# Splitting a normalization on ACT into two parts, at two places of its step and one step earlier

## The chip, the cores and the metric

The kernel runs on one core of a Trainium2 chip. The metric is device time in microseconds (us) of one execution; the figures given are medians of several runs. Five engines work side by side: PE (matmul), DVE (vector), ACT (scalar activations), POOL (elementwise) and SP (here it issues every DMA). Each engine executes its own instructions strictly in program order and waits on semaphores where another engine's result is needed.

## The reference, cut to what matters

The input is x, 32 images of 192 channels by 56 x 56 pixels, float32. Two residual blocks follow each other:

```python
x = x + attention(gn(x))   # gn: GroupNorm, 32 groups of 6 channels, no weights
x = x + conv(gn(x))        # 5x5 depthwise Gaussian after an integer shift
# gn: (v - mean) / sqrt(var + 1e-5) over the group
# attention: per 7x7 window, 12 heads of 16; q,k,v = w_qkv . gn(x)
#   softmax(q k^T / 4 + bias) v, then w_proj and b_proj
```

The change touches how gn(x) of the first block is made, and nothing of what is computed.

## The kernel before, in words

**Precision.** Matrix operands are float16 pairs: a high part and the rest, so that three float16 matmuls stand for one float32 matmul. The high part is made by ACT, the rest ("lo") by DVE or POOL as full value minus high part.

**Steps.** An image has 64 windows, worked in 32 pairs. All engines run a loop over images, and inside it 32 unrolled steps p = 0 to 31, one per pair. The work is software pipelined by hand: in step p an engine does stage after stage for different pairs, in the fixed order in which its `body` function lists them. That order and the semaphores decide everything; nothing is planned at run time. This text calls the time from one max-transposing matmul (L604, `turn`) to the next a step.

**One pair, in the order of its stages.** PE `scores` (L586, L594) writes the logits; DVE `maximum` (L1030) reduces them; PE `turn` (L604) transposes the maxima; ACT `shift_hi` (L832, tile mov) and DVE `shift_lo` (L1036, mov) split them; PE `shifted` (L613, L620) writes transposed logits minus maximum; ACT `exp` (L827, prob) follows one step later; DVE `prob_hi` (L1045), POOL `prob_lo` (L1201); PE `attend` (L637); DVE `normalize` (L1050, L1055, tile osb); ACT `out_hi` (L840), POOL `out_lo` (L1207); PE `turn_out` (L647) transposes the output into pX, which lies in the bank pO that `attend` writes; ACT `turned_out` (L848, tile om) copies it away. `attend` waits until the copy of the pair before is done, and `project` (L658 to L662) waits for the copies of the four pairs of a window row.

**Chunks.** The image has four chunks of eight pairs. For chunk c, ACT `norm` (L760 to L786) makes gn(x) in four calls s = 0 to 3, one per step: s = 0 and 1 for the first 128 channels of two window rows (from xm), s = 2 and 3 for the last 64 (from xt). Each call is two activations over the same source at L784: one writes the full value in float32 (xnf, two slots, by s % 2) and one the high part in float16 (xnh or xnt). After s = 0 and 1, POOL `norm_lo` (L1179 to L1185) makes xnl in the next step; after s = 2 and 3, DVE `tail_lo` (L988 to L994) makes the low half of xnt, also in the next step, between `shift_lo` and `v_lo` (L1022). `norm_step` (L285 to L290) sets the steps for all three engines: 2 to 5, 10 to 13, 18 to 21 and 26 to 29.

**Who needs it.** PE `qk` (L537 to L551) runs in six steps per chunk, k = 0 to 5; for the chunk normalized in steps 2 to 5 these are steps 6 to 11, and so on, so that steps 2, 3, 10, 11, 18, 19, 26 and 27 have the last two `qk` calls of the chunk before. ACT `qk_hi` (L788 to L811: one activation for k = 0 and 1, two for k = 2 to 5) and DVE `qk_lo` (L996, in the next step) split their result. PE `values` (L553) runs in odd steps; its split is ACT `v_hi` (L819) and DVE `v_lo` (L1022) in the next step. `project` runs in even steps (two calls in step 2, none in step 4).

**The second block.** In steps 10 to 28 the image before goes through `blur`, two matmul stages around the split z (ACT L883, DVE L1132); the split of its input is xc (ACT L891, POOL L1231). In steps 13 to 28 PE has both stages in each step; the second waits for DVE's z.

**ACT's order in a step** (L865 to L899): `exp`, `out_hi`, `v_hi`, `project_out` (L852), `shift_hi`, z, xc, `norm`, `qk_hi`, `turned_out`. **DVE's order** (L1081 on): `maximum`, `qk_lo`, `prob_hi`, the blur result, `normalize`, `shift_lo`, `tail_lo`, `v_lo`, z, statistics (L1139 to L1156). **PE's** (L684 on): `attend`, `scores`, `turn`, first blur stage, `qk`, `turn_out`, `shifted`, second blur stage, `values`, `project`, small group sums (L531, L533).

Of the kernel before, what the change touches and what calls it, by code (L numbers as in the profile page):

```python
# [31 lines left out]
ACT = mybir.ActivationFunctionType  # L32
# [12 lines left out]
PPC = PAIRS // NCH  # L45
# [92 lines left out]
def build(nc, x, w_in, b_out, table, rel, offset, cf, ch, scratch, out):  # L138
    images = x.shape[0]
    ctx = ExitStack()  # L140
    with ctx:
# [12 lines left out]
        xnh = sb("xnh", [128, 2 * CHUNK], F16)  # L154
# [92 lines left out]
        def nth(name, i, k):  # L247


            return i.base * PER[name] + (i.shift * PER[name] + k)  # L250

        def due(name, i, k):

            first = i.base if isinstance(i.base, int) else 1
            return (first + i.shift) * PER[name] + k > 0
# [17 lines left out]
        def wmajor(ap):  # L273
            return ap.rearrange("p (wx yi xi) -> p wx yi xi", yi=WS, wx=NWX)
# [9 lines left out]

        def norm_step(p, att, nxt):  # L285

            for lo, shift, c, on in ((2, 0, 2, att), (10, 0, 3, att), (18, 1, 0, nxt), (26, 1, 1, nxt)):
                if on and lo <= p < lo + 4:
                    return shift, c, p - lo
            return None  # L290
# [462 lines left out]
        def _(act):  # L753
# [3 lines left out]
            act.activation(tapv, tapv, ACT.Exp, scale=-1.0 / (2 * SIGMA ** 2)).then_inc(S["setup_act"], 1)  # L757
            act.wait_ge(S["setup"], SET_ALL)

            def norm(i, c, s):  # L760

                row, tail = 2 * c + s % 2, s // 2
                act.wait_ge(S["gn1_pool"], nth("gn1_pool", i, 2))

                done = PPC // 2 * (c - 1) - (0 if s % 2 else 2)
                if due("v_pe", i, done):
                    act.wait_ge(S["v_pe"], nth("v_pe", i, done))
                if due("qk_pe", i, 6 * (c - 1)):
                    act.wait_ge(S["qk_pe"], nth("qk_pe", i, 6 * (c - 1)))

                if tail:
                    act.wait_ge(S["xnl_p"], nth("xnl_p", i, 2 * c + s - 1))
                elif due("xtl_d", i, 2 * c + s - 1):
                    act.wait_ge(S["xtl_d"], nth("xtl_d", i, 2 * c + s - 1))
                t = slice(ROW * (row % 4), ROW * (row % 4) + ROW)
                if tail:
                    h, u = 64 * (row // 4), slice(ROW * (row % 4), ROW * (row % 4) + ROW)
                    src, g = windows(xt[h:h + 64, par(i), u]), slice(h, h + 64)
                    hi, full = xnt[0:64, t], xnf[0:64, s % 2, :]
                else:  # L780
                    src, g = windows(xm[:, par(i), ROW * row:ROW * row + ROW]), slice(0, 128)
                    hi, full = xnh[:, t], xnf[:, s % 2, :]
                for o in (full, hi):
                    a = act.activation(wmajor(o), src, ACT.Identity, bias=gbias[g, tail:tail + 1],  # L784
                                       scale=grs[0][g, tail:tail + 1])
                a.then_inc(S["xnh_a"], 1)  # L786

            def qk_hi(i, c, g):  # L788
                act.wait_ge(S["qk_pe"], nth("qk_pe", i, 6 * c + g + 1))
# [75 lines left out]
            def body(i, prev, att, nxt):  # L865
                for p in range(PAIRS):
# [6 lines left out]
                        v_hi(i + v[0], v[1])  # L873
                    for n, row, tail in before(proj_step, p, prev, att, nxt):
                        project_out(i + n, row, tail)
                    if att:
                        shift_hi(i, p)
                    b = blur_step(p, 13, prev)
# [7 lines left out]
                    if b is not None:  # L886
# [2 lines left out]
                        if b >= 2:  # L889
                            act.wait_ge(S["c1_pe"], nth("c1_pe", i - 1, b - 1))  # L890
                        act.copy(xc[:, b % 2, 0, :], xcf[0:SX, b % 2, :]).then_inc(S["xch_a"], 1)  # L891
                    n = norm_step(p, att, nxt)
                    if n:
                        norm(i + n[0], n[1], n[2])
                    q = qk_step(p, att, nxt)
                    if q:
                        qk_hi(i + q[0], q[1], q[2])
                    for n, q in at(p, 3, prev, att, nxt):
                        turned_out(i + n, q)  # L899

            bodies(act, body)

# [378 lines left out]
```

## Time and profile before

| what | value |
|---|---|
| median of 3 runs | 6182.63 us (6164.22 to 6187.85) |
| the profiled execution: its own time | 6163.97 us |
| its span, first to last instruction | 6162.2 us |
| busy: PE, DVE, ACT, POOL | 88%, 69%, 62%, 58% of the span |
| images, steps per image | 32, 32 |

The profiled execution is 0.3% under the median. Its span leaves 1.8 us of its time outside. Busy shares say little here: each engine waits in some steps and is full in others, so the profile is read step by step in the timeline, beside the view of the waits, which sums idle time by the instruction that waited and the one that released it.

### The profile page before, as it was taken

How to read it: one execution, taken by the hardware profiler on the slowest of the kernel's cores; microseconds unless marked ns; L12 is line 12 of the kernel's file. 1: busy time of each engine (PE TensorE's matmuls, PEld its weight loads, DVE VectorE, ACT ScalarE, POOL GpSimd, SP SyncE). 2: the span in 40 equal slices, each digit the busy share in tenths (PEclk: the TensorE clock that was granted, in tenths of full speed). 3: DMA queues.
4: the chain of work that ended last, by engine and by line, in shares of the span. 5: the costliest groups of instructions: out<-in, count | busy, mean ns of one | idle time of the engine just before them, and what ended most of it. 6: DMA issues, size and time to landing. Idle time of an engine off the chain costs nothing. (4 is left out here: it accounts for less than half of the span.)

```text
span 6162.2 us, 258882 instructions
## 1 busy us (share of the span) xinstructions
PE 5409.0 (88%) x97992; PEld 4490.2 (73%) x97992; DVE 4255.1 (69%) x9682; ACT 3790.8 (62%) x8451; POOL 3580.1 (58%) x3940
## 2 busy tenths in 40 slices
PE   5888889988898888889888898888898889899896
PEld 3777777777777777777777777777777777777775
DVE  3776667777777767777767777767777766677763
ACT  1666666666666666666666666666666666666662
POOL 0565556665556655566655566655566655566654
PEclk9999999999999999999999999999999998999996
DMA  2555655555655555655555655555655555555553
GB/s 61 123 130 138 138 134 120 129 134 136 139 134 117 135 135 132 141 132 118 137 134 133 143 127 122 137 133 136 137 128 127 134 137 134 134 123 127 133 118 72
DMA packets 1352972, 790.32 MB, mean 128 GB/s; under 512 B 1187528, under 2 KB 1237128, under 8 KB 1344008
## 3 DMA queue, kind: packets, MB, share of 16 engines
q1 hardware_dynamic: 1351816, 774.03, 55.1%
q8 instruction: 832, 13.63, 1.0%
q14 instruction: 324, 2.65, 0.1%
HBM read 157.09 MB, written 154.14 MB: 51 GB/s over the span
## 5 line engine op out<-in xcount | busy, mean ns | idle before, releaser
L1207 POOL TENSOR_TENSOR o<-osb,o 128x192 f16<-128x192 f32 x1024 | 624.5, 610 | 1768.8 <-ACT o L840 1754.1
L1201 POOL TENSOR_TENSOR probl<-prob,probh 98x588 f16<-98x588 f32 x1024 | 1332.5, 1301 | 298.1 <-DVE probh L1045 183.8
L637 PE MATMUL pO<-vv,probh 98*49 98x34 f16 x24576 | 1023.2, 225 | 103.9 <-ACT om L848 85.6
L637 PEld LDWEIGHTS pO<-vv,probh 98*49 98x49 f16 x24576 | 872.6, 122 | 313.1 <-issue 251.7
L832 ACT ACTIVATE mov<-pT 12x98 f16<-12x98 f32 x1024 | 248.1, 242 | 1329.6 <-PE pT L604 1329.5
L637 PE MATMUL pO<-vv,probl 98*49 98x34 f16 x12288 | 995.2, 228 | 54.5 <-issue 54.5
L637 PEld LDWEIGHTS pO<-vv,probl 98*49 98x49 f16 x12288 | 778.0, 122 | 58.4 <-issue 58.3
L1030 DVE TENSOR_REDUCE mx<-pS 128x12 f32<-128x588 f32 x1024 | 777.2, 759 | 34.1 <-issue 15.9
L620 PE MATMUL pT<-qst,kst 96*98 96x49 f16 x12288 | 760.4, 208 | 11.5 <-issue 11.4
L827 ACT ACTIVATE prob<-pT 98x588 f32<-98x588 f32 x1024 | 672.3, 657 | 105.8 <-PE pT L620 97.2
L620 PEld LDWEIGHTS pT<-qst,kst 96*98 96x98 f16 x12288 | 696.5, 133 | 13.8 <-issue 13.6
L1045 DVE CAST probh<-prob 98x588 f16<-98x588 f32 x1024 | 531.4, 519 | 203.9 <-ACT prob L827 191.0
L586 PE MATMUL pS<-biasT,addb 128*64 128x294 f16 x4096 | 619.2, 312 | 18.4 <-DMA kst<-mix 17.3
L594 PEld LDWEIGHTS pS<-kst,qst 96*64 96x64 f16 x12288 | 589.2, 118 | 30.0
L594 PE MATMUL pS<-kst,qst 96*64 96x98 f16 x12288 | 610.9, 214 | 0.0
L1050 DVE RECIPROCAL rden<-pO 128x12 f32<-128x12 f32 x1024 | 233.3, 228 | 521.2 <-PE pO L637 516.4
L613 PE MATMUL pT<-mov,biasT 128*98 128x98 f16 x6144 | 479.0, 218 | 32.0 <-DVE mov L1036 29.0
L1036 DVE SCALAR_TENSOR_TENSOR mov<-pT,mov 12x98 f16<-12x98 f32 x1024 | 257.4, 251 | 354.0 <-ACT mov L832 338.7
L1004 DVE SCALAR_TENSOR_TENSOR mix<-pQ,cst,mix 128x392 f16<-128x392 f32 (+1 forms) x512 | 320.8, 627 | 242.7 <-ACT mix L810 239.0
L1231 POOL TENSOR_TENSOR xc<-xcf,xc 114x336 f16<-114x336 f32 x512 | 447.4, 874 | 69.3 <-ACT xc L891 30.2
L613 PEld LDWEIGHTS pT<-mov,biasT 128*98 128x98 f16 x6144 | 398.5, 133 | 73.4 <-ACT mov L832 45.3
L1242 POOL TENSOR_TENSOR xcf<-xr,coef 114x336 f32<-114x336 f32 x512 | 384.6, 751 | 105.7 <-DVE coef L1123 57.0
(190 smaller groups left out, 16140.3 us busy)
## 6 DMA issues: line engine op xcount, KB each, us to landing
kst<-kh SPq DMA_DIRECT2D x1536, 98.0 KB, 2.2
qst<-qh SPq DMA_DIRECT2D x1536, 49.0 KB, 2.3
qst<-mix SPq DMA_DIRECT2D x768, 98.0 KB, 2.9
kst<-mix SPq DMA_DIRECT2D x768, 98.0 KB, 2.2
vv<-cv SPq DMA_DIRECT2D x1024, 73.5 KB
xr<-x_scratch SPq DMA_DIRECT2D x32, 2352.0 KB, 12.3
out<-xr SPq DMA_DIRECT2D x256, 294.0 KB
x_scratch<-xm SPq DMA_DIRECT2D x256, 196.0 KB, 3.3
```

Source lines behind the costliest of these rows:

```text
L586: pe.matmul(pS[half, bank, 0:HB], addb[:, half], biasT[:, HB * bank:HB * bank + HB], start=True, stop=False, skip_group_check=True)
L594: mm = pe.matmul(o, qst[:, c % 2, t:t + 64], kst[:, c % 2, hp, PW * w:PW * w + PW], start=False, stop=True, skip_group_check=True)
L613: pe.matmul(pT[0:98, bank, at:at + PW], biasT[:, PW * hp:PW * hp + PW], mov[:, :], start=(hp % 3 == 0), stop=False, skip_group_check=True)
L620: mm = pe.matmul(pT[0:98, bank, a:a + NT], kst[:, c % 2, hp, PW * w:PW * w + PW], qst[:, c % 2, t:t + NT], start=False, stop=True, skip_gr ...
L637: mm = pe.matmul(pO[64 * win:64 * win + NT, OW * hp:OW * hp + OW], b[0:98, p % 2, PW * hp + NT * win:PW * hp + NT * win + NT], vv[:, g % 2 ...
L827: act.activation(banked(prob[0:98, p % 2, :]), pT[0:98, :, 0:HB], ACT.Exp).then_inc(S["exp_a"], 1)
L1030: dve.tensor_reduce(mx[:, :].rearrange("p (b h) -> p b h", b=2), src, AX.X, ALU.max).then_inc(S["max_d"], 1)
L1045: dve.tensor_copy(probh[0:98, p % 2, :], prob[0:98, p % 2, :]).then_inc(S["ph_d"], 1)
L1201: pool.tensor_tensor(probl[0:98, p % 2, :], prob[0:98, p % 2, :], probh[0:98, p % 2, :], ALU.subtract).then_inc(S["pl_p"], 1)
L1207: pool.tensor_tensor(o16[:, p % 2, C:2 * C], osb[:, p % 2, :], o16[:, p % 2, 0:C], ALU.subtract).then_inc(S["ol_p"], 1)
L1231: pool.tensor_tensor(xc[:, b % 2, 1, :], xcf[0:SX, b % 2, :], xc[:, b % 2, 0, :], ALU.subtract).then_inc(S["xcl_p"], 1)
L1242: pool.tensor_tensor(v, src, spread(coef[:, cols], HW), ALU.mult).then_inc(S["xcf_p"], 1)
```

## The change

`norm` gets a last argument and issues one of its two activations per call. ACT's body calls it twice per step: for the full value right before `shift_hi`, with all the waits, and for the high part at the end of the step, behind `turned_out`. `norm_step` starts each chunk one step earlier, at 1, 9, 17 and 25, and with it `norm_lo` on POOL and `tail_lo` on DVE. No instruction is added or removed.

```diff
-            for lo, shift, c, on in ((2, 0, 2, att), (10, 0, 3, att), (18, 1, 0, nxt), (26, 1, 1, nxt)):
+            for lo, shift, c, on in ((1, 0, 2, att), (9, 0, 3, att), (17, 1, 0, nxt), (25, 1, 1, nxt)):
...
-            def norm(i, c, s):
+            def norm(i, c, s, hi):
...
-                act.wait_ge(S["gn1_pool"], nth("gn1_pool", i, 2))
...
+                if not hi:
+                    act.wait_ge(S["gn1_pool"], nth("gn1_pool", i, 2))
...
+                    if tail:
+                        act.wait_ge(S["xnl_p"], nth("xnl_p", i, 2 * c + s - 1))
+                    elif due("xtl_d", i, 2 * c + s - 1):
+                        act.wait_ge(S["xtl_d"], nth("xtl_d", i, 2 * c + s - 1))
...
-                for o in (full, hi):
-                    a = act.activation(wmajor(o), src, ACT.Identity, bias=gbias[g, tail:tail + 1],
-                                       scale=grs[0][g, tail:tail + 1])
-                a.then_inc(S["xnh_a"], 1)
+                a = act.activation(wmajor(o), src, ACT.Identity, bias=gbias[g, tail:tail + 1],
+                                   scale=grs[0][g, tail:tail + 1])
+                if hi:
+                    a.then_inc(S["xnh_a"], 1)
...
+                    n, q = norm_step(p, att, nxt), qk_step(p, att, nxt)
+                    if n:
+                        norm(i + n[0], n[1], n[2], False)
                     if att:
                         shift_hi(i, p)
...
-                    n = norm_step(p, att, nxt)
-                    if n:
-                        norm(i + n[0], n[1], n[2])
-                    q = qk_step(p, att, nxt)
                     if q:
                         qk_hi(i + q[0], q[1], q[2])
-                    for n, q in at(p, 3, prev, att, nxt):
-                        turned_out(i + n, q)
+                    for m, o in at(p, 3, prev, att, nxt):
+                        turned_out(i + m, o)
+                    if n:
+                        norm(i + n[0], n[1], n[2], True)
```

## Rows read from the trace of the kernel before

Times in the timeline rows are the start and the length in us, both from the start of the span. Image 20 stands for all: its steps 18 to 22 start at 3941.03, 3948.08, 3954.11, 3959.22 and 3964.63.

**Rows 1.** The page, part 1: busy time and share of each engine

```profile
PE 5409.0 (88%) x97992; PEld 4490.2 (73%) x97992; DVE 4255.1 (69%) x9682; ACT 3790.8 (62%) x8451; POOL 3580.1 (58%) x3940
```

**Rows 2.** Waits: engine, line, releaser: us in total, times, longest us

```profile
POOL o L1207 <- ACT o L840: 1754.1, 837, 8.2
ACT mov L832 <- PE pT L604: 1329.5, 1023, 7.6
...
PE pV L658 <- ACT om L848: 194.4, 125, 1.8
...
PE pQ L505 <- DVE xnt L993: 146.3, 128, 7.4
...
PE pO L637 <- ACT om L848: 85.6, 141, 1.2
```

**Rows 3.** Timeline of ACT, image 20, step 18, and the start of step 20

```profile
3941.34 0.24 ACT L832 ACTIVATE mov<-pT 12x98 f16<-12x98 f32 x1 [1.21 <-PE pT L604]
...
3942.62 0.75 ACT L784 ACTIVATE xnf<-xm,gbias,grs 128x392 f32 x1
3943.28 0.73 ACT L784 ACTIVATE xnh<-xm,gbias,grs 128x392 f16 x1
3943.91 0.57 ACT L807 ACTIVATE mix<-pQ,cst 128x392 f16<-128x392 f32 x1
...
3945.11 0.41 ACT L848 ACTIVATE om<-pO 128x294 f16<-128x294 f16 x1
...
3954.42 0.24 ACT L832 ACTIVATE mov<-pT 12x98 f16<-12x98 f32 x1 [0.64 <-PE pT L604]
```

**Rows 4.** Timeline of PE, image 20, step 18

```profile
3942.27 0.33 PE L550 MATMUL pQ<-xnt,wtl 128*128 128x392 f16 x1
...
3943.84 0.21 PE L507 MATMUL pM<-amat,z 112*112 112x112 f16 x1
3945.67 0.33 PE L658 MATMUL pV<-om,wmh 128*128 128x392 f16 x1 [1.61 <-ACT om L848]
```

**Rows 5.** Timeline of PE, image 20, steps 21 and 22

```profile
3961.71 0.26 PE L505 MATMUL pM<-amat,z 112*112 112x112 f16 x1 [0.52 <-DVE z L1132]
...
3966.55 0.33 PE L505 MATMUL pQ<-xnh,wmh 128*128 128x392 f16 x1 [1.18 <-DVE xnt L993]
```

**Rows 6.** Timeline of PE, image 20, steps 3 to 5

```profile
3855.31 0.26 PE L637 MATMUL pO<-vv,probh 98*49 98x34 f16 x4 [0.71 <-ACT om L848]
...
3859.21 0.26 PE L637 MATMUL pO<-vv,probh 98*49 98x34 f16 x4 [0.45 <-ACT om L848]
...
3862.34 0.71 PE L613 MATMUL pT<-mov,biasT 128*98 128x98 f16 x6 [0.24 <-DVE mov L1036]
```

**Rows 7.** Timeline of PE, image 20, step 12

```profile
3908.37 0.34 PE L647 MATMUL pO<-identh,o 128*128 128x128 f16 x3 [1.21 <-DVE osb L1055]
...
3909.56 0.33 PE L658 MATMUL pV<-om,wmh 128*128 128x392 f16 x1
```

**Rows 8.** Timeline of DVE, image 20: step 12, step 20, step 21

```profile
3908.63 0.56 DVE L1022 SCALAR_TENSOR_TENSOR cv<-pV,cv 98x384 f16<-98x384 f32 x1
...
3955.22 0.56 DVE L1022 SCALAR_TENSOR_TENSOR cv<-pV,cv 98x384 f16<-98x384 f32 x1
3955.69 0.50 DVE L1132 SCALAR_TENSOR_TENSOR z<-pM,z 112x336 f16<-112x336 f32 x1
...
3959.99 1.13 DVE L993 TENSOR_TENSOR xnt<-xnf,xnt 64x392 f16<-64x392 f32 x1
```

**Rows 9.** Source line L993, DVE: ns min/median/max of all

```profile
L993 DVE TENSOR_TENSOR xnt<-xnf,xnt x256: 548/659/1146, 105.4 to 5972.9; 64x392 f16<-64x392 f32 x128
```

**Rows 10.** Timeline of POOL, image 20, step 20

```profile
3954.40 1.30 POOL L1201 TENSOR_TENSOR probl<-prob,probh 98x588 f16<-98x588 f32 x1 [0.16 <-POOL o L1207]
```

**Rows 11.** Windows, image 20, step 26: length, busy by engine, then clock, DMA share, GB/s

```profile
3990.10:3991.70 1.60, 0.10 (x2) 0.09 (x2) 0.61 (x1) 1.56 (x4) 0.00 (x0) 1.00 0.46 93
3991.70:3995.10 3.40, 3.40 (x63) 2.63 (x64) 2.21 (x6) 1.46 (x4) 2.29 (x3) 0.71 0.49 108
```

More of the change, by code:

```diff
@@ L758, in _ @@
             act.wait_ge(S["setup"], SET_ALL)
-            def norm(i, c, s):
+            def norm(i, c, s, hi):
                 row, tail = 2 * c + s % 2, s // 2
-                act.wait_ge(S["gn1_pool"], nth("gn1_pool", i, 2))
[L765 to L774, printed above, removed]
+                if not hi:
+                    act.wait_ge(S["gn1_pool"], nth("gn1_pool", i, 2))
+                    done = PPC // 2 * (c - 1) - (0 if s % 2 else 2)
+                    if due("v_pe", i, done):
+                        act.wait_ge(S["v_pe"], nth("v_pe", i, done))
+                    if due("qk_pe", i, 6 * (c - 1)):
+                        act.wait_ge(S["qk_pe"], nth("qk_pe", i, 6 * (c - 1)))
+                    if tail:
+                        act.wait_ge(S["xnl_p"], nth("xnl_p", i, 2 * c + s - 1))
+                    elif due("xtl_d", i, 2 * c + s - 1):
+                        act.wait_ge(S["xtl_d"], nth("xtl_d", i, 2 * c + s - 1))
                 t = slice(ROW * (row % 4), ROW * (row % 4) + ROW)
@@ L778, in norm @@
                     src, g = windows(xt[h:h + 64, par(i), u]), slice(h, h + 64)
-                    hi, full = xnt[0:64, t], xnf[0:64, s % 2, :]
+                    o = xnt[0:64, t] if hi else xnf[0:64, s % 2, :]
                 else:
                     src, g = windows(xm[:, par(i), ROW * row:ROW * row + ROW]), slice(0, 128)
-                    hi, full = xnh[:, t], xnf[:, s % 2, :]
-                for o in (full, hi):
-                    a = act.activation(wmajor(o), src, ACT.Identity, bias=gbias[g, tail:tail + 1],
-                                       scale=grs[0][g, tail:tail + 1])
-                a.then_inc(S["xnh_a"], 1)
+                    o = xnh[:, t] if hi else xnf[:, s % 2, :]
+                a = act.activation(wmajor(o), src, ACT.Identity, bias=gbias[g, tail:tail + 1],
+                                   scale=grs[0][g, tail:tail + 1])
+                if hi:
+                    a.then_inc(S["xnh_a"], 1)
             def qk_hi(i, c, g):
```

## The prediction

> **What bounds the kernel now.** I read the page's busy shares first: PE 88% [rows 1]. A share is a mean over 32 unlike steps, so the next view is the waits, for what holds PE up, and then the timeline of one image, for where. Three waits of PE matter, and all end on the normalization: `project` and `attend` on ACT's copy om (194.4 and 85.6 us), `qk` on the low half xnt (146.3 us) [rows 2]. Together 426.3 us, 13.3 us per image.
>
> The timeline of step 18 shows the first [rows 3, 4]. PE's last blur matmul ends at 3944.05 (3943.84 + 0.21) and `project` starts at 3945.67. It waits for om, which ACT reaches only at 3945.11: the two norm activations (3942.62 to 3943.91 before mix begins, 1.29 us) and mix come first. Steps 2, 10, 18 and 26 are alike; 125 waits for 128 such steps. The second is in step 22: `qk` waits 1.18 us for `tail_lo` [rows 5], 128 times, in steps 6, 14, 22, 30. The third is `attend` after the next norm step, 0.71 and 0.45 us [rows 6].
>
> ACT is not short of time. It waits 1329.5 us for PE's `turn` in front of mov [rows 2], 1.21 us in step 18 and 0.64 us in step 20 [rows 3].
>
> **The change, part by part.** No work is added. The pair costs 1.29 to 1.40 us of ACT before and after (0.75 + 0.73, overlapping where they stand together) [rows 3].
>
> *One step earlier.* `tail_lo` for s = 3 runs in steps 5, 13, 21, 29, so xnt is ready before `qk`. This takes the 146.3 us: 4.6 us per image, all of it, since the other things `qk` needs, xnh and xnl, are older still. `norm_lo` moves past one round of POOL's `out_lo`, `prob_lo` and `add_residual`; POOL waits 1754.1 us for ACT [rows 2], so I cost it at nothing. If that cover were gone, ACT's s = 2 call would stand in front of mov waiting for xnl, with `shift_hi` and all of `shifted` behind it. gn1 statistics are made in step 15, two steps ahead of the new step 17. No DMA is issued by these calls, and SP's queue passes nothing.
>
> *om before the high part.* In step 18 mix can start at 3942.62 instead of 3943.91, just after `qk` ends (3942.27 + 0.33) [rows 3, 4]: om and `project` come 1.29 us earlier. Step 26 is the same. In step 2 there is no blur ahead of mix, which then meets the end of `qk` some 0.4 us after the place of the norm (an estimate from the five `qk` matmuls' 0.83 us), so 0.9. In step 10 I take 0: DVE is late next there; in step 12 PE already stands 1.21 us waiting for osb [rows 7], with DVE full of statistics. Sum 3.5 us per image (bounds 0 and the whole 194.4 / 32 = 6.1; the timeline is nearest to the value taken).
>
> *`attend` behind it.* With om ahead of the high part these waits vanish in steps 20 and 28, at their mean of 85.6 / 141 = 0.61 us each [rows 2]. In step 4 the 0.71 us is eaten because ACT's mov comes late (below), but the 0.45 in step 5 goes [rows 6]. In step 12 I take 0, for DVE. Sum 1.6 us (bounds 0 and 85.6 / 32 = 2.7).
>
> *The full value before mov.* It needs 0.70 us net (0.75 less overlap), and the high part at the end of the step before 0.66. Step 17 had no norm, so ACT has 1.36 us more to do before mov of step 18, against 1.21 us idle: 0.15 late. After that the work from mov to mov is what it was, and mov is late by what a step gets shorter less the idle time there was: 0.6 to 0.7 less 0.64, some 0.1 us, in step 20 [rows 3]. With blur and `qk` ahead of it `shifted` can't start before 3942.60, 1.26 us after mov [rows 3, 4], and can bear that. So nothing is lost there. Without blur, ACT idles some 0.6 us for `qk` where the norm used to fill the time, and mov of step 4 keeps its old place: that is why the 0.71 is eaten.
>
> *`tail_lo` for s = 2 in a new place.* It moves from steps 5, 13, 21, 29 to 4, 12, 20, 28. Even steps have `v_lo` behind it, and 20 and 28 also z, for which PE's second blur stage waits. Today z in step 20 starts at 3955.69, straight after `v_lo` at 3955.22 [rows 8], in time for PE. The odd step 21 shows the price: `tail_lo` took 1.13 us and PE waited 0.52 us for z, without `v_lo` between [rows 5, 8]. I take 1.0 us, between the median 0.659 and the maximum 1.146 us [rows 9], as POOL is at work there, plus 0.1 for the late mov: 1.1 us in each of 20 and 28, 2.2 per image. In step 12 `v_lo` would end at 3908.63 + 0.56 + 1.0 = 3910.19, and `project` there, which overwrites the same bank, starts at 3909.56 [rows 7, 8]: 0.6 us. In step 4 DVE is the next bound: statistics, `maximum` and osb move back, and `shifted` of step 5, which waits for DVE's mov already [rows 6], is late by most of the 1.0; I take 0.8. Sum of returns 3.6 us (bounds: 0, if DVE catches up everywhere, and 4 x 1.15 = 4.6).
>
> What a `tail_lo` costs beside POOL deserves a second look. The rows give 0.548 to 1.146 us for one shape [rows 9], and in step 20 POOL's 1.30 us `prob_lo` ends at 3955.70, just past the point where `tail_lo` would start [rows 10]. The Trainium skill, SBUF — State Buffer, section "SBUF: two separate sides", says that VectorE with two SBUF operands and GpSimd hold a shared port pair exclusively and the loser blocks for the whole instruction. By that rule the moved ones would all be near the maximum, 0.146 us more in each of 128, and the estimate of the time 19 us higher; the spread in the rows agrees with it.
>
> *Clock.* In step 26 PE was idle (0.10 busy of 1.60 us) at granted clock 1.00, and in the next 3.40 us the mean was 0.71, partly at the 1.2 GHz level [rows 11]; 3.40 x 0.29 is 1.0 us lost. Shorter stalls should bring some back: between 0 and 1.0 in each of 96 steps (2, 18, 26), less new falls after the stalls of 20 and 28. I take 27 us.
>
> **Sum.** Gains 4.6 + 3.5 + 1.6 = 9.7, returns 3.6, net 6.1 us per image, 195 us for 32; with the clock 222. From the profiled 6164 that is 5942. The profiled execution lies 0.3% (19 us) under the median, so **5961 us** against 6182.6, 3.6% faster.
>
> **The rivals.**
>
> *A, no cover for the full value (slower).* Its place is between `v_hi` or `project_out` and `shift_hi`. If ACT arrives there with no idle time left, each of 16 steps per image pays 0.70 us: 16 x 32 x 0.70 = 358 us, less 310 (gains) plus 115 (returns): +163, 6346 us. It decides once the mean loss per norm step is over 195 / 512 = 0.38 us. For it: only 0.64 us idle in step 20; against: 1.21 in step 18 [rows 3]. Chance 0.09.
>
> *B, the wait changes its name.* As in step 12 [rows 7], DVE becomes next late in every group; then only the 146 us of `qk` are gained, and 115 returned: 6152 us, no measurable change. For it: DVE at 69% [rows 1]; against: in step 18 PE's wait ends on om, right behind ACT [rows 3, 4]. Chance 0.11. That the split does nothing, om being held up by something other than the norm, gives the same sum; [rows 3] speaks against it.
>
> *C, the clock comes back and DVE has room.* Returns 0 to 1 us per image and all 96 us of the clock: 6183 - 310 + 16 - 96, about 5793. For it: the fall follows the stall directly [rows 11]; against: `z` in step 20. Chance 0.14.
>
> **How the numbers follow.** Forecast 0.66, with its own range 5880 to 6060 (returns at either bound, and a third of the `project` gain lost). A range of 5780 to 6130 takes in most of C and the way towards B; it leaves out A, half of B and the far end of C, about 2 in 10. A change under 0.5%, 31 us, can't be told from none. Faster: forecast, C and a little of B, 0.81; same 0.10; slower 0.09.
>
> **What would show it.** In the waits, PE `qk` <- xnt should be gone; `project` <- om should fall from 194 to about 85 us and `attend` <- om from 86 to about 40. New should be PE on z (L505, pM) in steps 20 and 28, about 1 us each, and on DVE's cv in step 12. ACT's idle time before mov should fall well below 1329, with `shifted` hardly later after `turn`. In step 18 om should directly follow mix, with xnh behind it. I am wrong if PE waits for mov in most norm steps (A), or if the three old waits are gone and the step lengths of 18, 19, 26 are not (B).

## The result and the profile after

The change makes the kernel 1.0% faster: 6120.26 us (6111.29 to 6131.22, 4 runs) against 6182.55 (6164.22 to 6187.85, 4 runs) of the kernel before, a ratio of 0.9905 with a 95% interval of 0.9878 to 0.9932. The forecast was 5961 us, 3.6%. The direction is right and the time lies inside the range; the gain is 62 us of the 222 forecast.

The page, part 1, of the kernel after, whose profiled execution took 6131.22 us with a span of 6129.4:

```profile
PE 5484.4 (89%) x97992; PEld 4569.7 (75%) x97992; DVE 4239.2 (69%) x9682; ACT 3806.8 (62%) x8451; POOL 3533.7 (58%) x3940
```

Against [rows 1] this splits the result in two. PE's time outside its busy time fell from 6162.2 - 5409.0 = 753.2 us to 6129.4 - 5484.4 = 645.0, by 108.2. Its busy time, for the same 97992 matmuls, rose by 75.4: they ran at the lower clock more often (the mean granted clock of the span went from 0.929 to 0.906). 108.2 less 75.4 is the 32.8 us between the two profiled spans. The forecast had 195 and a gain of 27 here.

The two profiled executions are not typical ones: the one before is the shortest of its four, 18 us under their median, and the one after the longest, 11 us over, so the spans show 33 of the 62 us. In the four executions after, the clock differs: 6131, 6125, 6116 and 6111 us had mean granted clocks of 0.906, 0.908, 0.911 and 0.912. So up to some 30 of the 75.4 us can belong to the choice of the executions; no second profile settles it.

The waits of the kernel after (engine, line, releaser: us in total, times, longest us). Behind L833 all lines have moved by one to seven against the kernel before; PE's have not.

```profile
ACT mov L833 <- PE pT L604: 1132.3, 812, 6.0
...
PE pS L586 <- DMA kst<-mix: 96.9, 49, 4.5
...
PE pV L658 <- ACT om L849: 75.8, 126, 0.9
...
PE pM L505 <- DVE z L1134: 71.8, 83, 1.1
PE pO L647 <- DVE osb L1057: 68.8, 77, 1.7
...
PE pS L586 <- DVE mx L1032: 49.1, 41, 1.7
...
PE pM L505 <- DVE xr L1114: 38.3, 75, 0.7
...
PE pQ L505 <- DVE xnt L995: 7.4, 1, 7.4
```

Of the three waits in [rows 2], `project` on om fell from 194.4 to 75.8 us, `attend` on om is gone, and of `qk` on xnt one wait of 7.4 us is left, as long as the longest before. Five other names stand there instead. Before, three of them read:

```profile
PE pO L647 <- DVE osb L1055: 36.4, 104, 1.4
...
PE pS L586 <- DMA kst<-mix: 17.3, 11, 4.5
...
PE pS L586 <- DVE mx L1030: 0.7, 2, 0.5
```

So the scores (pS) wait longer for a DMA and newly for the maximum, and `turn_out` waits longer for osb. The other two are the blur (pM) on z, 44.0 us before, and on xr, 10.4 us before.

Step 18 is the part that went as drawn. ACT, image 20 (start, length, both in us):

```profile
3928.69 0.60 ACT L808 ACTIVATE mix<-pQ,cst 128x392 f16<-128x392 f32 x1
...
3929.91 0.42 ACT L849 ACTIVATE om<-pO 128x294 f16<-128x294 f16 x1
3930.35 0.74 ACT L784 ACTIVATE xnh<-xm,gbias,grs 128x392 f16 x1
```

and PE, the same step:

```profile
3928.32 0.33 PE L550 MATMUL pQ<-xnt,wtl 128*128 128x392 f16 x1
...
3930.47 0.33 PE L658 MATMUL pV<-om,wmh 128*128 128x392 f16 x1 [0.36 <-ACT om L849]
```

Mix starts 0.04 us after `qk`'s last matmul ends, om follows it, the high part comes last, and `project` waits 0.36 us where it waited 1.61 [rows 3, 4].

What follows rests on a table worked out from the two traces, and from those of three experiments: the time from one `turn` to the next, and in it the time with neither matmul nor weight load on PE, as a mean over images 2 to 29. The last three columns have the time alone. Steps not shown differ between before and after by 0.6 us at most, but for 11 (5.60 to 4.90).

| step | before: time, idle | after: time, idle | e4 | e15 | e14 |
|---|---|---|---|---|---|
| 2 | 7.71, 1.73 | 6.17, 0.79 | 6.17 | 6.17 | 6.17 |
| 3 | 5.13, 0.67 | 4.42, 0 | 4.42 | 4.42 | 4.42 |
| 4 | 4.20, 0.63 | 6.11, 2.27 | 4.78 | 6.06 | 4.90 |
| 5 | 7.26, 0.42 | 7.85, 0.36 | 7.44 | 7.85 | 7.42 |
| 6 | 8.31, 1.15 | 6.41, 0.01 | 6.73 | 7.25 | 8.45 |
| 9 | 7.01, 0.58 | 6.77, 0.48 | 8.36 | 8.80 | 9.18 |
| 12 | 5.88, 0.61 | 8.41, 1.84 | 7.95 | 8.33 | 6.34 |
| 14 | 6.45, 0.70 | 5.33, 0.04 | 5.48 | 5.50 | 6.24 |
| 18 | 7.47, 1.57 | 5.80, 0.33 | 5.80 | 5.80 | 5.80 |
| 19 | 6.26, 0.52 | 5.29, 0 | 5.29 | 5.29 | 5.29 |
| 20 | 5.11, 0.10 | 7.03, 1.58 | 5.67 | 7.11 | 5.65 |
| 22 | 6.80, 1.15 | 5.69, 0.29 | 5.90 | 5.69 | 5.95 |
| 26 | 7.14, 1.47 | 5.80, 0.33 | 5.80 | 5.80 | 5.80 |
| 27 | 5.88, 0.21 | 5.29, 0 | 5.29 | 5.29 | 5.29 |
| 28 | 5.02, 0.09 | 6.47, 1.06 | 5.11 | 6.38 | 5.11 |
| 30 | 6.48, 1.62 | 7.66, 2.53 | 8.87 | 4.60 | 4.69 |
| 31 | 4.54, 0 | 6.08, 0 | 6.05 | 4.73 | 5.08 |
| all 32 | 186.26, 19.08 | 184.85, 15.67 | 183.32 | 182.87 | 179.61 |

Steps 2, 3, 6, 11, 14, 18, 19, 22, 26 and 27 gained 11.6 us per image. Steps 4, 5, 12, 20, 28, 30 and 31 gave 11.1 of it back. Four places have to be explained.

**Steps 20 and 28** are the forecast's own return. DVE, image 20, step 20 of the kernel after:

```profile
3939.77 1.01 DVE L995 TENSOR_TENSOR xnt<-xnf,xnt 64x392 f16<-64x392 f32 x1
3940.82 0.56 DVE L1024 SCALAR_TENSOR_TENSOR cv<-pV,cv 98x384 f16<-98x384 f32 x1
3941.29 0.50 DVE L1134 SCALAR_TENSOR_TENSOR z<-pM,z 112x336 f16<-112x336 f32 x1
```

and PE, the same step:

```profile
3939.18 0.23 PE L505 MATMUL pM<-amat,xc 114*112 114x112 f16 x1 [0.74 <-DVE xr L1114]
...
3941.84 0.26 PE L505 MATMUL pM<-amat,z 112*112 112x112 f16 x1 [0.88 <-DVE z L1134]
```

`tail_lo` stands ahead of `v_lo` and z, takes 1.01 us, and PE waits 0.88 us for z. The wait for xr, the blur result that DVE reads out of the same bank, is another matter: it isn't in the forecast. On the mean of images 2 to 29 step 20 has 0.87 us for z and 0.74 for xr, and step 28 has 0.91 and 0.19.

**Step 30** is the scores of the next image's first pair. They need chunk 0's q and k stacked by 36 DMAs, which SP issues one after the other. SP's issues of image 20 in the kernel before (start and time of the group's issuing in us, number of DMAs behind the x):

```profile
3988.56 3.38 SPq L431 DMA_DIRECT2D vv<-cv  x4
3992.06 8.44 SPq L419 DMA_DIRECT2D kst<-kh  x12
4000.77 2.11 SPq L492 DMA_DIRECT2D out<-xr  x2
4002.99 5.62 SPq L413 DMA_DIRECT2D qst<-mix  x6
4008.65 3.79 SPq L419 DMA_DIRECT2D kst<-mix  x6
```

and in the kernel after:

```profile
3972.41 3.38 SPq L431 DMA_DIRECT2D vv<-cv  x4
3975.91 8.12 SPq L419 DMA_DIRECT2D kst<-kh  x12
3984.30 1.22 SPq L492 DMA_DIRECT2D out<-xr  x2
3985.63 6.17 SPq L413 DMA_DIRECT2D qst<-mix  x6
3991.85 3.78 SPq L419 DMA_DIRECT2D kst<-mix  x6
```

with PE, image 20, step 30 of the kernel after:

```profile
3998.56 0.46 PE L586 MATMUL pS<-biasT,addb 128*64 128x294 f16 x2 [2.07 <-DMA kst<-mix]
```

From the first issue, which waits for DVE's `v_lo` of step 26, to the last it is 23.9 us before (4012.44 - 3988.56) and 23.2 after (3995.63 - 3972.41); over images 2 to 29 the means are 24.25 and 24.15, then 2.4 and 2.6 us until the scores. That chain did not shorten, while steps 26 to 29 did, from 22.26 to 21.78 us. Before, the scores waited 0.31 us for it on the mean, and 1.27 us of it were hidden behind the wait of `qk` for xnt in step 30; that cover is gone.

**Steps 4 and 12** are DVE's. In step 4, image 20, of the kernel before (`turn` at 3856.81) DVE starts the maximum here:

```profile
3859.30 0.77 DVE L1030 TENSOR_REDUCE mx<-pS 128x12 f32<-128x588 f32 x1
```

and in the kernel after (`turn` at 3841.80) DVE and PE have

```profile
3843.20 1.11 DVE L995 TENSOR_TENSOR xnt<-xnf,xnt 64x392 f16<-64x392 f32 x1
...
3845.97 0.77 DVE L1032 TENSOR_REDUCE mx<-pS 128x12 f32<-128x588 f32 x1
...
3846.79 0.46 PE L586 MATMUL pS<-biasT,addb 128*64 128x294 f16 x2 [1.42 <-DVE mx L1032]
```

The moved `tail_lo` stands ahead of the maximum, which starts 4.17 us behind `turn` where it started 2.49, and the scores, which overwrite what the maximum reads, wait for it. On the mean this is 1.31 us in step 4, in 28 of 28 images, and nothing before.

DVE, image 20, end of step 11 and step 12 of the kernel after:

```profile
3888.34 0.77 DVE L1032 TENSOR_REDUCE mx<-pS 128x12 f32<-128x588 f32 x1
3889.02 0.36 DVE L1064 BATCH_NORM_AGGREGATE gmv<-gst 128x2 f32<-128x48 f32 x1
3889.30 0.20 DVE L1065 BATCH_NORM_AGGREGATE gmv<-gst 128x2 f32<-128x24 f32 x1
3889.42 1.20 DVE L1006 SCALAR_TENSOR_TENSOR mix<-pQ,cst,mix 128x392 f16<-128x392 f32 x2
3890.66 0.64 DVE L1047 CAST probh<-prob 98x588 f16<-98x588 f32 x1
3891.33 0.23 DVE L1052 RECIPROCAL rden<-pO 128x12 f32<-128x12 f32 x1
3891.59 0.36 DVE L1057 TENSOR_TENSOR osb<-pO,rden 128x192 f32<-128x192 f32 x1
```

No gap from the maximum to osb. The order and the lengths are those of the kernel before, but the steps ahead are shorter, step 11 by 0.7 us on the mean, so that PE comes to `turn_out` earlier against this chain and waits 1.66 us for osb. In image 20 it was 1.21 us before [rows 7], which isn't typical: on the mean of images 2 to 29 it was 0.50 us, and it is 1.56 now. `turn` of step 12 doesn't wait; the time is lost behind it.

**The clock** falls behind these stalls. Windows of the kernel after, image 20: steps 30, 31, 4 and 5 (length, busy by engine in the order PE, PEld, DVE, ACT, POOL, then granted clock, DMA share, GB/s):

```profile
3992.36:3999.68 7.32, 5.16 (x88) 3.81 (x85) 3.60 (x9) 2.55 (x6) 3.91 (x4) 0.90 0.57 129
3999.68:4004.99 5.31, 5.31 (x91) 4.15 (x89) 2.33 (x6) 2.39 (x6) 1.08 (x2) 0.81 0.90 162
3841.80:3847.91 6.11, 3.67 (x78) 2.95 (x74) 5.31 (x14) 3.17 (x7) 2.77 (x4) 0.74 0.63 136
3847.91:3855.77 7.86, 7.47 (x95) 6.94 (x94) 2.62 (x7) 2.06 (x5) 2.77 (x3) 0.50 0.96 289
```

Step 31 has no idle time at all and takes 5.31 us at 0.81 where it took 4.35 at 1.00 before. Step 5, at the 1.2 GHz level throughout, follows the idle time of step 4. A fall of the granted clock begins in step 4 in 28 of 28 images (14 before), in step 12 in 24 (8), in step 30 in 24 (4); in steps 2 and 18 none begins any more (14 and 18 before).

### The profile page after: what moved, and what is told of

Same layout as the page of the kernel before. It is cut to its first block and busy times, and to the rows that moved or that the text cites. A ratio compares the mean times of both kernels' runs of the same rounds, so it can differ in the third digit from the quotient of the medians.

```text
span 6129.4 us, 258882 instructions
## 1 busy us (share of the span) xinstructions
PE 5484.4 (89%) x97992; PEld 4569.7 (75%) x97992; DVE 4239.2 (69%) x9682; ACT 3806.8 (62%) x8451; POOL 3533.7 (58%) x3940
## 5 line engine op out<-in xcount | busy, mean ns | idle before, releaser
L1209 POOL TENSOR_TENSOR o<-osb,o 128x192 f16<-128x192 f32 x1024 | 579.5, 566 | 1622.2 <-ACT o L841 1610.5
L833 ACT ACTIVATE mov<-pT 12x98 f16<-12x98 f32 x1024 | 245.9, 240 | 1134.2 <-PE pT L604 1132.3
L586 PE MATMUL pS<-biasT,addb 128*64 128x294 f16 x4096 | 641.4, 321 | 146.3 <-DMA kst<-mix 96.9
L594 PEld LDWEIGHTS pS<-kst,qst 96*64 96x64 f16 x12288 | 610.0, 122 | 35.3
L594 PE MATMUL pS<-kst,qst 96*64 96x98 f16 x12288 | 632.6, 218 | 0.0
L1233 POOL TENSOR_TENSOR xc<-xcf,xc 114x336 f16<-114x336 f32 x512 | 434.3, 848 | 69.3 <-ACT xc L895 30.2
L849 ACT ACTIVATE om<-pO 128x294 f16<-128x294 f16 x1024 | 424.1, 414 | 40.5 <-PE pO L647 29.4
```

The costliest lines, as they stand in the source:

```text
L586: pe.matmul(pS[half, bank, 0:HB], addb[:, half], biasT[:, HB * bank:HB * bank + HB], start=True, stop=False, skip_group_check=True)
L594: mm = pe.matmul(o, qst[:, c % 2, t:t + 64], kst[:, c % 2, hp, PW * w:PW * w + PW], start=False, stop=True, skip_group_check=True)
L849: act.activation(om[:, r % 2, :, t].rearrange("p b (w j) -> p b w j", w=2), pX.rearrange("p b (w j) -> p b w j", w=2)[:, :, :, 0:NT], ACT. ...
L1209: pool.tensor_tensor(o16[:, p % 2, C:2 * C], osb[:, p % 2, :], o16[:, p % 2, 0:C], ALU.subtract).then_inc(S["ol_p"], 1)
L1233: pool.tensor_tensor(xc[:, b % 2, 1, :], xcf[0:SX, b % 2, :], xc[:, b % 2, 0, :], ALU.subtract).then_inc(S["xcl_p"], 1)
```

## The experiments

Each ratio is to the kernel before, measured beside the experiment (6172 to 6183 us). In the first four the quoted theories are M (the gains are those of the forecast, the losses are DVE's and SP's lateness) and A (the full value ahead of mov makes ACT late, as in the prediction's rival A); K holds that the clock falls wherever the stalls are.

**e1, the earlier steps alone.** The new step numbers, with `norm` undivided in its old place.

```diff
-            for lo, shift, c, on in ((2, 0, 2, att), (10, 0, 3, att), (18, 1, 0, nxt), (26, 1, 1, nxt)):
+            for lo, shift, c, on in ((1, 0, 2, att), (9, 0, 3, att), (17, 1, 0, nxt), (25, 1, 1, nxt)):
```

> The kernel before with the new steps alone (norm at 1, 9, 17, 25; both activations at the old place). Theory M: the split and the shift earn separately, and the shift's earnings are taken back by DVE, whose tail_lo of s = 2 now runs in steps 4, 12, 20, 28 in front of v_lo, statistics and z, and by the half clock behind the new stalls. By the per-step table that is a gain of 4.1 us per image (steps 6, 14, 22) against 8.4 lost (steps 4, 5, 12, 20, 28): slower than before, about 6300 us. Rival A: the full value in front of mov makes ACT late, and that takes the gain back. Then this kernel, without it, keeps the 4.1 us: about 6050 us.

Measured 6199.73 us, ratio 1.0031 (1.0013 to 1.0050). A falls; M has the sign, and was too high. The `qk` waits of steps 6, 14 and 22 go (22: 6.80 to 5.29 us), and `tail_lo`'s new place takes as much back (step 28: 5.02 to 6.40, 12: 5.88 to 7.24). Steps 18 and 26 keep their wait for om.

**e2, the split alone.** `norm` in two parts as in the change, at the old steps: the change without the lines of e1, so that ACT's body has

```diff
+                    if n:
+                        norm(i + n[0], n[1], n[2], False)
                     if att:
                         shift_hi(i, p)
...
+                    if n:
+                        norm(i + n[0], n[1], n[2], True)
```

> The changed kernel with the old steps (2, 10, 18, 26): two parts at two places, copy of the turned output between them. Theory M: keeps what steps 2, 3, 10, 11, 18, 19, 26, 27 gained (7.7 us per image), loses nothing on DVE, gives some 1.2 us back in SP's queue: about 5975 us, faster than the changed kernel. Rival A: ACT is late in front of mov here as well: 6150 us or more.

Measured 6129.66 us, 0.9914 (0.9881 to 0.9948): neither. The gains of steps 2, 3, 18, 19, 26 and 27 are all there, to 0.01 us of the changed kernel's. But step 12 has 1.60 us idle for osb though no `tail_lo` came into it, and step 30 takes 8.87 us. So the losses of steps 12 and 30 don't need the earlier steps; they appear when the split makes the steps ahead shorter. And the whole change (0.9905) can't be told from the split alone: the earlier steps, which cost 0.3% by themselves, bring nothing measurable on top of it.

**e3, `tail_lo` last in DVE's step,** behind z and the statistics; else the changed kernel.

```diff
-                    m = norm_step(p - 1, att, nxt)
-                    if m and m[2] >= 2:
-                        tail_lo(i + m[0], m[1], m[2])
...
+                    m = norm_step(p - 1, att, nxt)
+                    if m and m[2] >= 2:
+                        tail_lo(i + m[0], m[1], m[2])
```

> The changed kernel with tail_lo moved behind z and the statistics in DVE's step. Theory M: PE's wait for z in steps 20 and 28 (1.58 and 1.06 us of idle) goes, and the half clock behind it, 3.4 us per image; what maximum and osb lose in steps 4 and 12 stays for the most part: 6010 to 6080 us, the less the more SP's queue takes. Rival A: 6120 us as before.

Measured 6099.31 us, 0.9849 (0.9815 to 0.9883): between A and M. Step 20, where `tail_lo` now follows z, of image 20, DVE:

```profile
3919.88 0.50 DVE L1131 SCALAR_TENSOR_TENSOR z<-pM,z 112x336 f16<-112x336 f32 x1
...
3920.88 1.15 DVE L995 TENSOR_TENSOR xnt<-xnf,xnt 64x392 f16<-64x392 f32 x1
```

PE's wait for z is gone (step 20: 7.03 to 5.82 us, step 28: 6.47 to 5.11). That is 2.6 us per image, and the image got shorter by 0.9: among others, step 30 went from 7.66 to 8.78 and step 22, where `qk` waits for xnt again, from 5.69 to 6.68.

**e4, both `tail_lo` of a chunk in the odd step** 5, 13, 21 or 29, in the place of e3.

```diff
-                    if m and m[2] >= 2:
-                        tail_lo(i + m[0], m[1], m[2])
+                    if m and m[2] == 3:
+                        tail_lo(i + m[0], m[1], 2)
+                        tail_lo(i + m[0], m[1], 3)
```

> The changed kernel with both tail_lo of a chunk in steps 5, 13, 21, 29, behind z and v_lo. Theory M: the stalls of steps 4, 12, 20, 28 go (8.3 us per image with their clock); two tail_lo in one step cost some 2 us, SP's queue takes 1 to 2: about 5975 us. Rival A: 6120 us as before. Rival K (the clock falls anyway, wherever the stalls are): idle time falls but half-clock time stays near 33 us per image, about 6060 us.

Measured 6072.59 us, 0.9811 (0.9780 to 0.9842), nearer to K's number than to M's. Step 4 is mended (6.11 to 4.78), and step 30 stands at 8.87, 3.70 of it idle. Part of what is saved ahead of step 30 is lost in it, as a chain of fixed length would have it.

**e5 and e6, one of SP's stores of x1 later,** in the changed kernel and in the kernel before. M' holds that SP is full from step 18 on, so that four DMAs fewer ahead of the stack bring it earlier.

```diff
-                    if p % PPC == PPC - 1 and p > PPC and att:
-                        store_x1(i, p // PPC - 1)
+                    if p in (15, 29, 31) and att:
+                        store_x1(i, {15: 0, 29: 1, 31: 2}[p])
```

> The changed kernel with one edit: SP issues the second of the four stores of x1 (four DMAs, some 4 to 5.5 us of its queue) in step 29, behind the last of chunk 0's stack, and not in step 23 ahead of it. M' (SP's queue is full from step 18 on, and the scores of the next image's first chunk wait for the stack's last DMAs): the wait of pS for the stack in step 30 (2.5 us per image) and the half clock behind it in step 31 go, step 30 from 7.7 to about 5.3 us and step 31 from 6.1 to about 4.6, some 3.8 us per image: about 6000 us. K (the stall is only where the lost time happens to fall, and the half clock goes with the load of the whole image): the wait turns up elsewhere, 6100 to 6130 us.

> The kernel before with the same one edit of SP's order. M': SP had room there, its stack came 1 us too late in some images only (step 30 idle 1.6 us, of which most is the wait of qk that stays): a gain of 0.5 to 1.2 us per image, 6145 to 6170 us, much less than for the changed kernel. K: no change, 6183 us within 0.3%. If the gain is as large as for the changed kernel, the SP queue was the bound of both and the change did not bring it out.

Measured 6177.32 us, 1.0003 (0.9986 to 1.0020), and 6236.04 us, 1.0110 (1.0079 to 1.0142): both about 1% slower than without the edit. M' falls. SP's own waits in e5:

```profile
SPq L431 <- DVE cv L1024: 386.5, 93, 14.1
```

It was 279.8 us in the kernel after: with room ahead of step 26, SP waited longer for `v_lo`, and the chain from there to the last stack took 24.2 us as before. The queue's load is not what counts, but what stands between step 26's `v_lo` and the stack's end. The store, put ahead of chunk 1's stack and the read of x1, delayed both: idle time of step 9 went from 0.48 to 3.57 us.

**e7 and e8, the read of x1.** In steps 8 and 9 of e4 two of v's issues take 4.4 and 4.6 us behind the read of x1 (2352 KB), which SP issues ahead of them. e7 issues the read from ACT's queue in step 7, e8 on SP behind v's spread and the load of x; both have e5's edit too, which by itself cost 1%, so that their times don't price the read's move alone.

> The fourth experiment's kernel (both tail_lo of a chunk in odd steps) with the store in step 29 and the read of x1 (one DMA of 2352 KB, 12.5 us to land) issued from ACT's queue behind mov of step 7, not on SP ahead of v's spread and the load of x. M': v's issues of 4.4 and 4.6 us in steps 8 and 9 fall to 0.8 us each, the stall of attend for vv in step 9 (2.06 us) goes, the load of x is issued some 8 us earlier, so DVE's statistics don't idle 1.3 us in step 10 and osb of step 12 (1.65 us) isn't late; with steps 30 and 31, 8 to 10 us per image: 5760 to 5830 us. K: 6040 to 6075 us. If the read itself fills the DMA engines, v and x land as late as before and only steps 30 and 31 are gained: 5920 to 5960 us.

> As the run before, but the read of x1 stays on SP's queue and is issued behind v's spread and the load of x in step 6. M': the same stalls of steps 9, 10 and 12 go, but the read lands about 5 us later, in step 10, where POOL wants it for the blur, so some 1 us per image is returned: 5800 to 5880 us. K: 6040 to 6075 us. If the qh stack behind the read is held up instead (12 issues), chunk 2's scores in step 15 wait for it and the gain of steps 9 to 12 is given back: about 5950 us.

Measured 6116.32 us, 0.9922 (0.9897 to 0.9947), and 6059.34 us, 0.9828 (0.9796 to 0.9860). v's issues fall to 0.8 us, and `attend` of step 9 still has 2.27 and 2.15 us idle (2.10 in e4). Windows of e8, image 20, steps 8 and 9, columns as above:

```profile
3820.01:3824.35 4.34, 4.34 (x89) 3.36 (x85) 3.83 (x12) 3.39 (x8) 2.32 (x3) 1.00 0.91 246
3824.35:3833.01 8.66, 6.43 (x102) 5.00 (x99) 4.39 (x11) 4.42 (x10) 4.12 (x4) 0.85 1.05 278
```

The DMA share is 0.91 and 1.05 there, as v's issues end 5.8 us before the step's `turn` and not 2.8 us after it as in e4; but the profile of e8 names no releaser for the wait of `attend`, so that full DMA engines are its likely cause and not a shown one. The load of x came earlier in e8, step 10 lost 0.26 us where it had lost 0.73, and step 12 still had 1.39 us of idle time, nearly all for osb: its cause isn't the load of x.

**e9 and e10, SP's chain of step 26 cut.** On e4: the outputs of blur step 11 behind the stack (e9), and v's spread of step 26 behind kst<-kh as well (e10).

```diff
                     b = blur_step(p, 15, prev)
+                    b = 11 if prev and p == 28 else None if b == 11 else b
...
-                    if v:
+                    if v and p != 26:
                         spread_v(i + v[0], v[1] // 2)
...
                         stack(i + qk[0], qk[1], qk[2] // 2)
+                    if v and p == 26:
+                        spread_v(i + v[0], v[1] // 2)
```

> The fourth experiment's kernel (both tail_lo of a chunk in odd steps, 6072.6 us) with one edit of SP's order: the two output writes of blur step 11 are issued in step 28 behind the last of chunk 0's stack, not ahead of it. Theory Q (a chain of fixed length, v's spread, 12 kst<-kh, two outputs, 12 of mix, some 23 us of SP from step 26's v_lo to the scores of step 30; shorter steps only lengthen the wait at its end): the outputs cost 1.2 us and the first issue behind them 2.3 us in place of 0.6, so the idle time of step 30 falls from 3.7 to about 0.8 us, and part of the half clock of steps 30 and 31 (3.0 us) goes: 3.5 to 4.5 us per image, 5930 to 5965 us. K (the stall follows the image's DMA volume or the clock, wherever it is put): 6050 to 6080 us.

> The run before, and in step 26 alone v's spread (four issues, 3.4 us) goes behind the twelve kst<-kh. Q: the chain starts at qk_lo and not at v_lo, 3 to 5 us earlier; nothing is left of the wait in step 30, half a us per image more than the run before: 5910 to 5950 us, if v of pairs 28 to 31, which now lands about 8 us later, is still in time for attend of step 29; if it isn't, attend waits 1 to 3 us there and the time is 5970 to 6040 us. K: 6050 to 6080 us.

Measured 6024.01 us, 0.9758 (0.9728 to 0.9789), and 5988.98 us, 0.9704 (0.9672 to 0.9735). In e9 the chain takes 20.8 us instead of 24.7, and steps 30 and 31 go from 8.87 and 6.05 us to 4.80 and 4.75: more than expected, clock included. K falls. But 3.7 us of the 5.4 come back in steps 6 and 7, where chunk 1's stack is now late (idle of step 6: 0.34 to 2.61). That return was not expected; e10 has 2.1 us of it.

**e11 and e12, DVE's step 12.** The two aggregate instructions at the end of DVE's step, on e4 (e11) and on e9 (e12).

```diff
-                    if prev and p == 5:
-                        aggregate(1, i - 1)
-                    if nxt and p == 12:
-                        aggregate(0, i + 1)
...
+                    if prev and p == 5:
+                        aggregate(1, i - 1)
+                    if nxt and p == 12:
+                        aggregate(0, i + 1)
                     m = norm_step(p - 1, att, nxt)
```

> The fourth experiment's kernel with one edit on DVE: the two bn_aggr (0.57 us) of steps 5 and 12 stand at the end of DVE's step, not between maximum and mix's low part. Theory D (steps 4 and 12 are bound by DVE's own chain maximum, aggregate, mix low, probh, osb, which runs back to back there): PE's wait for osb falls from 1.65 to about 1.1 us in step 12 and by about 0.5 us in step 4, and with the half clock behind each 1.5 to 2.5 us per image: 5990 to 6025 us. If the late load of x is what makes DVE late in step 12 instead, nothing changes: 6060 to 6080 us.

> The edits of e9 and e11 together. Q and D act at different steps, so their gains add: 5860 to 5910 us. If they share the cause (the clock), the sum is no more than the larger one alone: about 5950 us.

Measured 6050.67 us, 0.9789 (0.9759 to 0.9820), and 6010.21 us, 0.9721 (0.9688 to 0.9754). DVE, image 20, step 12 of e11:

```profile
3836.48 1.27 DVE L1006 SCALAR_TENSOR_TENSOR mix<-pQ,cst,mix 128x392 f16<-128x392 f32 x2
...
3838.54 0.36 DVE L1057 TENSOR_TENSOR osb<-pO,rden 128x192 f32<-128x192 f32 x1
```

The wait for osb in step 12 falls by the 0.55 us expected, from 1.65 to 1.10, and step 12 with its clock from 7.95 to 6.85. D holds for step 12. Step 4 doesn't move (1.31 us idle in both), so D is wrong there. Against e4, e9 and e11 gain 0.0053 and 0.0022 of ratio and e12 has 0.0090, each ratio being known to some 0.003. So the gains add within the noise, and that of e11 is seen in its trace rather than in its time. All are smaller than expected: steps 6 and 7 grow from 11.3 us in e4 to 15.5 in e12.

**e15 and e16, the same SP edit on the two kernels.** e9's first line alone, on the changed kernel and on the kernel before.

> The changed kernel with e9's edit alone (the two output writes of blur step 11 behind chunk 0's stack on SP). Q: the wait of the scores in step 30 (2.47 us) and its half clock (1.8 us in step 31) go, steps 30 and 31 from 13.7 to about 9.5 us; step 6 takes back some of it, as in e9 (4.1 and 1.3 gained, 3.7 returned): net 0.5 to 2.5 us per image, 6040 to 6105 us. K: 6110 to 6130 us.

> The kernel before with the same edit. There the scores of step 30 wait 0.32 us for the stack, the larger wait of that step being qk for xnt (1.24 us). If the change brought SP's wait out, nothing is to be had here: 6165 to 6200 us. If SP's queue bound the kernel before as much, 2 us per image and more are gained: under 6120 us.

Measured 6049.26 us, 0.9782 (0.9744 to 0.9819), and 6158.59 us, 0.9959 (0.9939 to 0.9978). SP's issues in e15, image 20:

```profile
3920.73 3.37 SPq L431 DMA_DIRECT2D vv<-cv  x4
3924.22 8.59 SPq L419 DMA_DIRECT2D kst<-kh  x12
3932.93 3.71 SPq L413 DMA_DIRECT2D qst<-mix  x6
3936.67 4.82 SPq L419 DMA_DIRECT2D kst<-mix  x6
```

and its window of step 31:

```profile
3946.44:3950.94 4.50, 4.42 (x93) 3.81 (x90) 2.56 (x7) 2.39 (x6) 2.91 (x4) 1.00 0.72 141
```

The chain is 20.8 us (3941.49 - 3920.73), step 30 has no stall and step 31 runs at full clock. One edit of order brings 1.2 points of ratio on the changed kernel and 0.4 on the kernel before, where I expected none. The wait was there, small (0.31 us per image, some 10 of the 24 us gained; where the others come from I did not trace), and after the change the same edit is worth about three times as much.

**e13 and e14, issue or throughput.** e14 joins e10 and e11. e13 issues six of its eight output writes from ACT's queue, at the end of ACT's step: the same bytes, six issues fewer on SP, which waits for these writes before it issues the last two.

> The edits of e10 (output behind the stack, v's spread of step 26 behind kst<-kh) and of e11 (aggregate last) together. Their gains lie in different steps: e10 5989.0 less the 14 to 22 us that e11's edit brought elsewhere: 5965 to 5980 us.

> As e14, and six of the eight output writes of an image are issued from ACT's queue (steps 21, 23, 29), some 4 us per image less for SP to issue; the DMA engines move the same bytes. Theory Q (SP's issuing is what steps 30 to 9 wait for): chunk 1's stack comes earlier by the two writes that now stand ahead of it, the idle time of step 6 (1.4 us) and its half clock (1.8) fall by half, 1 to 2 us per image: some 30 to 60 us under e14. Theory T (the throughput of the DMA engines, busy for 0.9 to 1.05 of steps 5 to 9, sets these stalls): no change against e14 within 15 us. If ACT's issues stand in front of mov, slower than e14 by 1 to 2 us per image.

Measured 5976.68 us, 0.9674 (0.9637 to 0.9711), for e14, as expected; and 5973.95 us, 0.9668 (0.9628 to 0.9709), for e13, the same. By the time, that is T's forecast; by the steps, Q has its part. Step 6 falls from 8.45 to 6.92 and 7 from 5.20 to 4.49 us, so SP's issuing holds step 6 up (Q). Step 9 stays (9.18 to 9.07), which separates nothing: v's issues, behind the read of x1, end 3.8 us after its `turn` in both. For T in step 9 there are only e7 and e8, where v is issued earlier. What steps 6 and 7 gained, steps 23, 24 and 30 gave back (2.1 us). In step 30 the scores wait for the stack again, 1.06 us on the mean and 0.08 in e14; why, I did not trace further.

e14 is faster than both kernels: 3.3% under the kernel before, 2.3% under the changed one. Its PE is busy for 5359.7 us, 49 less than in [rows 1]; with the stalls the lost clock went too.

## Why the prediction was wrong

Two steps of it failed. *One step earlier* took the whole 146.3 us because "SP's queue passes nothing"; in step 30 the wait that went was followed by one for SP's chain of DMAs, and 2.1 of the 6.1 us net are missing there. And the *Clock*, put at 27 us back, took 75 in the profiled pair; most of the new loss lies behind the stalls of steps 12 and 30. The prices of steps 4 and 12 were also 1.5 us too small. Term by term:

*om before the high part: right.* Idle time of steps 2, 10, 18 and 26 fell by 0.94, 0.22, 1.24 and 1.14 us: 3.54 per image, forecast 3.5. e1 and e2 show that the split alone does it.

*`attend` behind it: under-sized.* The `attend` of steps 20 and 28 stands ahead of `turn`, so the table has it in 19 and 27: 0.52 and 0.21 us of idle time went, 0.61 each forecast. The one of step 12 (in row 11) lost 0.88 us where I took 0, and of steps 4 and 5 it was 4's that went (0.67 in row 3), which the forecast had eaten by a late mov; in row 4 waits for DVE took the place of 5's. Together 2.3 against 1.6 forecast, inside the bounds; but only 0.7 of it lies in the steps that the forecast named.

*The full value before mov: right.* ACT's wait before mov fell from 1329.5 to 1132.3 us, and step 18 shows no late mov. Rival A didn't come about.

*z in steps 20 and 28: right, its sum by luck.* PE waits 0.87 and 0.91 us for z, 1.8 us per image where 2.2 were forecast. Idle time rose by 1.48 and 0.97 us, 2.45 per image, because the wait for xr, which the sum didn't have, came beside it; e4, with no `tail_lo` in step 20, still has 0.74 us of it. The price of `tail_lo` was taken well: in steps 4, 12, 20 and 28 the median was 1.10, 0.93, 1.00 and 1.05 us, 1.02 on the mean, against 1.0 forecast; in their old steps these four had taken 0.96. The Trainium skill's rule of a shared port pair (SBUF — State Buffer, "SBUF: two separate sides") was read in the prediction as putting the moved ones near the maximum of 1.146 us [rows 9]; they stayed some 0.13 us below it on the mean, so that reading gave too much, and the rule itself isn't tested by these rows.

*One step earlier: this step failed.* "This takes the 146.3 us: 4.6 us per image, all of it", and "SP's queue passes nothing". In steps 6, 14 and 22 it did (1.14, 0.66 and 0.86 us of idle time). In step 30 `qk` no longer waited its 1.27 us, only for the scores behind it to wait 2.48 us for a DMA. I looked at what the moved calls issue, which is nothing, and not at what SP does while the steps get shorter: a chain of 24.2 us, from a DVE result in step 26 to the last stack, that the change does not shorten. Idle time rose by 0.91 us in step 30 where 1.2 of gain were forecast, so 2.1 of the 6.1 us were missing. e15 shows the cause: with two DMAs out of the chain, the stall is gone. And e2 shows that it isn't the lost cover alone: its step 30 has both waits, 1.18 us for xnt and 2.24 for the stack, as its steps 26 to 29 take 20.4 us, 1.8 less than before.

*`tail_lo` in steps 4 and 12: under-sized.* Forecast 0.8 and 0.6 us; idle time rose by 1.64 and 1.23. For step 12 the sum named v's copy behind `tail_lo`, which is 0.29 us of it on the mean. The larger part was `turn_out` waiting for osb, ahead of `tail_lo`: e2 has it without any `tail_lo` there, e11 took a third of it away by moving two instructions. The prediction had taken the 1.21 us of image 20 for a wait that PE had already; the mean was 0.50, so there was more for DVE to take. In step 4 the sum had `shifted` of step 5 late; what waits is the scores for the maximum. There e4 shows `tail_lo` to be the cause of 1.0 us (2.27 to 1.31); the rest is in e2 as well (1.35), with `tail_lo` in its old step, so it comes with the shorter steps ahead. Rival B's mechanism, DVE next late, holds in these two steps, and with the wait for xr in part in step 20.

*Clock: wrong sign; this step failed too.* Forecast 27 us back; PE's busy time grew by 75.4 in the profiled pair. The falls of steps 2 and 18 did go, as forecast: by the granted clock, 0.85 us per image in step 2 and 1.1 in 18 and 19 (length times the share of the clock not granted). I had allowed for new ones in 20 and 28, which cost some 0.6 us each. The new ones of longer stalls, which were not in the sum or too small in it, cost the most: 2.5 us per image in steps 12 and 13, 2.4 in 30 and 31, 1.0 in 4 to 6. That they hang on the stalls is shown for step 30: in e15 the stall is gone and step 31 takes 4.73 us, not 6.08.

In numbers: of the 189 us between the forecast change of the span (222) and the measured (33), 87 are idle time that did not go, more than covered by steps 30, 4 and 12 (2.1, 0.8 and 0.6 us per image), and 102 are clock, of which up to some 30 can come from the pair of executions that was profiled. By the medians the miss is 159 us.

What stays open: why step 6 takes back most of what e9 brings, beyond that chunk 1's stack is late there; what the kernel before gains in e16 beyond the wait of step 30; and whether the DMA engines limit step 9, which e7 and e8 point to and no run shows by itself.

## What to carry to other kernels

Before costing a shorter step, list the chains that cross several steps and don't scale with them, the DMA issue queue first: add up its issue times from the result that starts the chain to the consumer, and compare with the time that the shortened steps will leave. A saving ahead of such a consumer is kept only up to the slack there; here two DMAs moved behind the stack were worth about as much as the whole change (1.2 points of ratio, and 0.95). And price each stall that remains with the clock that follows it: a stall of 2.5 us cost another 1.5 in a step that had no idle time itself. A single image, too, may not stand for all: read the mean wait of a step beside it.

## What was not expected of the hardware

SP's issue of one DMA takes 0.6 us (median 0.597 over 6578 issues in the kernel after, 0.32 to 5.95), 0.59 for 49 KB as for 98 KB, so that they fill 5057 of the 6129 us of the span, 82%, which the busy shares of the page don't count. Two output writes of 294 KB cost the chain not their 1.2 us of issue but 3.4 to 3.9 (24.15 to 20.74 in e15, 24.70 to 20.77 in e9), mostly because the six issues behind them took 6.17 us and not 3.71 in image 20 (6.33 and 3.83 on the mean of images 2 to 29, after and e15). And moving the large read to another queue freed the issues behind it (4.5 us to under 1), and left 2.27 us of idle time in step 9, 2.10 in e4 (e7).
